# ACT issues the stores of the results itself; the loops over tiles are written out

### What does this kernel compute?

```python
def L0(x, edge_index, w_self, w_neigh, bias, gamma, beta):
    s, d = edge_index
    agg = segment_sum(x[s], d, num_segments=n) / maximum(cnt, 1.0)[:, None]
    h = x @ w_self.T + agg @ w_neigh.T + bias
    return relu(layer_norm(h) * gamma + beta)

def L1(x, edge_index, W_l, b_l, W_r, gamma, beta):
    h = layer_norm(x) * gamma + beta
    mean = segment_sum(h[src], dst, num_segments=n) / maximum(cnt, 1.0)[:, None]
    return relu(mean @ W_l.T + b_l + h @ W_r.T) + x

z   = layer_norm(x + L0(x, ...))      # eps 1e-5, no affine
out = layer_norm(z + L1(z, ...))
```

### What was edited?

ACT issues the two store pieces itself, right behind the activation that makes `zo`, after a wait for that activation's own semaphore. SP's two store functions go. A second part comes with it: the loops of PE, ACT, DVE and SP over the periods become Python loops, so that the program is written out for every tile, addresses and semaphore counts are constants, and the register-valued waits with their extra `sem_inc` on `s_tick` go. GpSimd's program is not changed.

```diff
-def over_periods(eng, period):
-    period(0, 0, 0, -1, True, False, False)
-    period(1, 1, 0, 0, True, True, False)
-    with eng.Fori(1, NT // 2 - 1) as i:
-        period(2 * i, 0, i, i - 1, True, True, True)
-        period(2 * i + 1, 1, i, i, True, True, True)
...
+def over_periods(period):
+
+    for t in range(NT + 2):
+        period(t, t % 2, t // 2, (t - 1) // 2, t < NT, 1 <= t <= NT, t >= 2)
...
-                def store(t, k, j):
-                    hold(sp, s_z, t + L * T + 1, s_tick)
-                    for first, count in PIECES:
-                        sp.dma_start((z1 if L == 0 else out)[bass.ds(t * PN + first, count), :],
-                                     zo[first:first + count, k, :]).then_inc(s_st[k], 16)
...
-                with sp.Fori(1, NT // 2) as i:
+                for i in range(1, NT // 2):
                     tile(2 * i, 0, i)
-                    store(2 * i - 2, 0, i - 1)
                     tile(2 * i + 1, 1, i)
-                    store(2 * i - 1, 1, i - 1)
-                store_last(NT - 2, 0)
-                store_last(NT - 1, 1)
...
                         wait(act, s_st[k], 32 * j + L * STORED)
                         act.activation(zo[0:PN, k, :], psH[0:PN, k, :], ACT.Identity, bias=shift[0:PN, :],
                                        scale=rstd1[0:PN, 0:1]).then_inc(s_z, 1)
+                        act.wait_ge(s_z, n + 1)
+                        for first, count in PIECES:
+                            act.dma_start((z1 if L == 0 else out)[t * PN + first:t * PN + first + count, :],
+                                          zo[first:first + count, k, :]).then_inc(s_st[k], 16)
...
-                over_periods(pe, period)
+                over_periods(period)
```

More of the change, by code:

```diff
@@ L712, in period @@
                             dense_step(t - 1, 1 - k, jp, c)
-                over_periods(act, period)
+                over_periods(period)
         @block.vector
@@ L970, in period @@
                                 v.tensor_tensor(bconst[0:PN, 1, :], psC[0:PN, 1, :], vec[0:PN, 3, :], ALU.add).then_inc(s_bconst, 1)
-                over_periods(v, period)
+                over_periods(period)
 def kernel(x, src, dst, L0_gnn_w_self, L0_gnn_w_neigh, L0_gnn_bias, L0_gnn_gamma, L0_gnn_beta,
```

### Where does the old version spend its time?

The page is one execution under the profiler, slowest core; times in us unless marked ns, Lnnn a source line. Parts: engine busy times, 40 slices in busy tenths (PEclk is TensorE's granted clock), DMA queues, the critical chain, the costliest instruction groups (busy, mean ns, idle before and its releaser), DMA issues.

```text
span 2043.9 us, 30989 instructions
## 1 busy us (share of the span) xinstructions
PE 1947.7 (95%) x6507; PEld 1050.3 (51%) x6507; DVE 1408.6 (69%) x2956; ACT 1138.9 (56%) x2112; POOL 1516.5 (74%) x1616
## 2 busy tenths in 40 slices
PE   5999999999999999999999999999999999999998
PEld 3655555555555555555544444444444444444444
DVE  6677777777777777777666666666666666666665
ACT  2555555555555555555555555555555555555555
POOL 6777777777777777777677777777777777777774
PEclk9999999999999999999999999999999999999999
DMA  8888888888888888888777777777777777777784
GB/s 278 268 247 250 251 245 252 244 255 244 253 246 251 248 248 252 244 254 244 228 226 230 240 231 238 233 237 235 235 239 231 239 231 239 232 238 236 234 239 147
DMA packets 182210, 491.19 MB, mean 240 GB/s; under 512 B 47549, under 2 KB 54077, under 8 KB 181794
## 3 DMA queue, kind: packets, MB, share of 16 engines
q0 software_dynamic: 128080, 419.94, 68.8%
q1 hardware_dynamic: 54098, 70.91, 10.4%
HBM read 465.12 MB, written 25.60 MB: 240 GB/s over the span
## 4 chain that ended last, share of the span: by engine, by line
DVE 24%; DMA 23%; PE 15%; ACT 15%; issue 12%; POOL 9%; DVEq 0%; POOLq 0%; SPq 0%; ACTq 0%
DVE low L865 17%; ACT high L631 15%; DMA rows<-x,ends 13%; DMA rows<-z,ends 10%; POOL rows L393 9%; PE psH L540 5%; DVE hot L813 5%; PE psA L525 4%; PE psA L521 3%; PE psA L522 2%; DVE psH L918 2%; DVEq L864 0%; DMA drow<-dst,rowi 0%; PE psX L589 0%; PE psA L534 0%
## 5 line engine op out<-in xcount | busy, mean ns | idle before, releaser
L865 DVE TENSOR_TENSOR low<-rows,high 128x512 fp32r<-128x512 f32 x1200 | 829.3, 692 | 589.3 <-ACT high L631 589.1
L631 ACT ACTIVATE high<-rows 128x512 fp32r<-128x512 f32 x1200 | 754.9, 630 | 859.5 <-DMA rows<-x,ends 428.2
L393 POOL DMA_INDIRECT rows<-x,ends x800 | 757.6, 947 | 251.0 <-DVE low L865 131.9
L393 POOL DMA_INDIRECT rows<-z,ends x784 | 741.7, 946 | 240.6 <-DVE low L865 120.9
L521 PE MATMUL psA<-high,hot 128*125 128x512 f32 x1200 | 620.0, 517 | 37.1 <-DVE low L865 24.7
L522 PE MATMUL psA<-low,hot 128*125 128x512 f32 x1200 | 474.3, 395 | 0.0
L525 PE MATMUL psA<-rows,hot 128*125 128x512 f32 x800 | 425.5, 613 | 0.0
L521 PEld LDWEIGHTS psA<-high,hot 128*125 128x125 f32 x1200 | 222.9, 186 | 386.9 <-DVE low L865 272.4
L540 PE MATMUL psH<-w,xT 128*125 128x512 f32 x800 | 407.8, 591 | 0.0
L540 PE MATMUL psH<-w,aT 128*125 128x512 f32 x800 | 407.5, 592 | 0.0
L518 PE MATMUL psC<-ones,hot 128*125 128x2 f32 x800 | 317.3, 397 | 5.7 <-DVE low L865 0.4
(11 more groups left out here) (109 smaller groups left out, 887.9 us busy)
## 6 DMA issues: line engine op xcount, KB each, us to landing
rows<-x,ends POOLq DMA_INDIRECT x800, 3.7
rows<-z,ends POOLq DMA_INDIRECT x784, 3.8
xT<-xcol SPq DMA_DIRECT2D x50, 250.0 KB, 4.0
xs<-x SPq DMA_DIRECT2D x50, 224.0 KB
z<-zo SPq DMA_DIRECT2D x50, 224.0 KB
xs<-z SPq DMA_DIRECT2D x50, 224.0 KB
out<-zo SPq DMA_DIRECT2D x50, 224.0 KB
w<-wT SPq DMA_DIRECT2D x2, 2048.0 KB, 10.4
```

Of the source, the lines that this page charges most:

```text
L393: pool.indirect_dma_start(rows[:, c, :], None, z1[0:LATE, :] if ahead else table[L], bass.IndirectOffsetOnAxis(ap=esrc[:, c:c + 1] if ahea ...
L631: act.activation(high[:, i % PARTS, :], rows[:, c, :], ACT.Copy).then_inc(s_high, 1)
L865: v.tensor_tensor(low[:, i % PARTS, :], rows[:, c, :], high[:, i % PARTS, :].bitcast(F32), ALU.subtract).then_inc(s_low, 1)
```

### How fast was the old version?

| | before |
|---|---|
| time, median of 3 runs (lowest to highest) | 2049.97 us (2049.17 to 2050.86) |
| profiled execution: its time, its span | 2045.72 us, 2043.9 us |
| PE busy | 1947.7 us (95%) x6507 |
| PE weight loads busy | 1050.3 us (51%) |
| DVE busy | 1408.6 us (69%) x2956 |
| ACT busy | 1138.9 us (56%) x2112 |
| POOL (GpSimd) busy | 1516.5 us (74%) x1616 |
| POOL indirect gathers | 800 of `x`, 784 and 16 of `z`; a mean of 947 and 946 ns for the two large groups |
| software queue (gathers) / hardware queue | 68.8% / 10.4% of the 16 DMA engines |
| instruction queues | 24 packets, 0.20 MB, and 8 packets, 0.13 MB |
| granted PE clock | 0.999 |

### Did it help?

Slower: a run takes 1.5% more time than it did.

The changed kernel takes 2079.43 us (median of 4 runs, 2078.02 to 2082.06) against 2050.4 us before (median of 4 runs, 2049.17 to 2050.86): a ratio of 1.0147, with a 95% interval of 1.0134 to 1.0159. It is 29 us, or 1.5%, slower.

A forecast was written before the change was run, and what follows sets the result against it. GpSimd's gathers were taken to bound the kernel, at 20.0 us per tile. The sum was 2050 + 0 for 100 tiles + 0 to 1 us at the edges, about 2050.5 us, range 2046 to 2058 us.

The forecast's parts named there:

- What bounds the kernel: GpSimd's gathers, 1.25 us apart (0.95 us descriptor making, 0.30 us between two), sixteen per tile: 20.0 us per tile.
- GpSimd's program stays as it is, so this term does not move: GpSimd's gathers over 100 tiles: 2000 us of a 2043.9 us span, unchanged because its program was already written out.
- The term of 2000 us: GpSimd's gathers: 20.0 us per tile over 100 tiles, predicted not to move.
- ACT's delay is caught up within two chunks: ACT, behind `zo`: store issues take about 1.1 us per tile, delay `high` of chunk 13, caught up within about two chunks.
- Written-out loops remove work from engines that wait anyway: Loops of PE, ACT, DVE, SP: writing them out removes branches and ticks from engines waiting for the gathers; 0 us summed.
- The strongest way to slower that was named: Four engines' program fetches: PE stalling, say, 0.2 us in each of 100 tiles gives 2070 us; slower overall had chance 0.20.
- The edges: Change of layers (POOL waits 6.67 and 2.10 us, read as waits for stores) and last period: 0 to 1 us together.

### Why was the prediction wrong?

The prediction was 2050.5 us, with a range of 2046 to 2058 us. The measured time was 2079.43 us. Below, `high` is the rounding that ScalarE (ACT) makes of each chunk of gathered rows, and `low = rows - high` the subtraction of VectorE (DVE) behind it.

- **What bounds the kernel: right.** It was read from the timeline that GpSimd's gathers set the pace, 0.95 us each with 0.30 us between two, so 20.0 us per tile. The loss is exactly there: GpSimd's busy time rose by 33.4 us in a profiled span that rose by 33.7 us, and a tile now takes 20.33 us (one gather starts at 626.30, and the same one of the next tile at 646.63).
- **"GpSimd's program stays as it is, so this term does not move": this step failed.** The prediction took the 0.95 us of a gather as fixed, whatever the other engines do. The term of 2000 us grew by some 28 us. The program stayed, the number and the order of its instructions stayed, but one of sixteen gathers per tile, in 89 of 100 tiles, went from 0.95 us to about 1.27 us. This is the main cause of the measured outcome: ACT's hold at its store issues (0.98 us) made VectorE run `low`, an instruction with two inputs from SBUF, across the start of a gather, and the gather waited until that `low` was nearly over. With the stores back on SP and the loops still written out, the kernel took 2047.32 us. With the stores on ACT as in the change and 0.41 us more of idle work behind them, which moved that `low` from 0.25 us ahead of the gather to 0.03 us behind it, it took 2048.75 us, and that gather was back to 0.95 us.
- **"ACT's delay is caught up within two chunks": about right as to ACT, whose `high` was back in step some two chunks later, but the conclusion that it costs nothing failed.** The hold was put at about 1.1 us and measured 0.98 us. The catching up is what did the damage: the instructions that normally keep a fixed distance to the gathers ran back to back for a moment and lost that distance. How long ACT takes mattered only through where they landed. With the stores on SyncE (SP) and ACT held by an idle activation in their place, for 0.82 us in place of 0.98 us, the gather took 1.11 us and the kernel 2063.04 us. With the change as it is and an idle activation of 8 columns behind the store issues, which held ACT 0.1 us longer, the gather took 1.35 us and the kernel 2083.98 us.
- **"Written-out loops remove work from engines that wait anyway": right by themselves.** The strongest way to slower that was named, fetches of the longer programs, did not come true: alone, with the stores on SP, they give a ratio of 1.000 (0.999 to 1.001). But they made ACT's hold at its store issues 0.26 us shorter than in the looped form, and that was enough: with loops kept and the stores on ACT the kernel took 2049.52 us, with loops written out 2079.43 us. Neither half costs anything alone.
- **The edges: a small term, sized too low.** Both waits at the change of layers are waits for stores, as read. The one before the second layer's first gather went from 6.67 us to 5.56 us, the one before its second tile's from 2.10 us to 4.21 us, and from the last gather of the first layer to the first of the second layer's second tile the time grew by 1.0 us. The two tiles behind that, in which one gather took 2.80 us beside four `low` in a row, grew by 1.6 us, of which 0.7 us is what any two tiles grew by. Together some 2 us, where 0 to 1 us was summed.

The Trainium skill, "SBUF — State Buffer", section "Who interferes with whom", states that a DVE instruction with two SBUF inputs contends with a GpSimd instruction that reads SBUF, that one with at most one SBUF input, outside the two-port modes, does not, and that the order of issue decides which of the two blocks. The traces agree on the first: a gather that begins while a `low` is under way ends later by the time that `low` still has to run, less 0.13 us. They agree on the second for the instructions with an input in PSUM: of 588 gathers that began within `hot` or an operation on `psH` none was longer than 0.96 us. On the third they agree in part. The gather took 0.95 us where it started 0.03 us ahead of `low`, but that `low` was not held by it either and took its usual 0.69 us. The same section tells of a probe in which `tensor_tensor` did not stall descriptor making. For this indirect gather it does, by up to 1.86 us. That the read which waits is the one of the index list is my inference; no run took the index list away.

### What carries over to other kernels?

When one engine paces a kernel, ask not only who waits for it but also what runs beside the start of each of its instructions. A delay elsewhere that is "caught up" changes that alignment, and the effect is not monotonic: the change cost 29 us, with an idle activation of 8 columns more on ACT it cost 37 us, and with one of 250 columns 1.7 us, which is within the noise. A group's mean (947 to 967 ns) looks harmless, so compare minimum, median and maximum, and look at what runs at the start of the long ones. Where GpSimd gathers bound the kernel, it is worth keeping VectorE's instructions with two SBUF inputs behind a gather's start. Here moving one 0.17 us instruction of VectorE to an earlier chunk gave back 11.5 us of the 29 us; a wait put in for the purpose was not tried.

### What did the runs show of the hardware?

- An indirect gather of 128 rows takes 0.94 to 0.96 us on GpSimd, with 0.30 us between two, for hundreds in a row. If a VectorE instruction with two SBUF inputs has been running for 0.05 us or more at its start, it is longer by that instruction's remaining time less 0.13 us (499 of 503 gathers within 0.01 us). Of several such instructions in a row it waits for the one under way, and in four cases at the start of the second layer it waited for the whole row (2.20 to 2.81 us). A cast with one input, from SBUF to SBUF, held one gather by the same rule (1.35 us). A `low` that begins during a gather is not held, it takes 0.69 us in the median.
- Two store issues from ACT behind a wait for its own result delayed ACT's next activation by 0.98 us with constant addresses and by 1.24 us with register addresses in a loop.
- The chain of waits was no guide to the limit. The chain that ended last had 24% on DVE and 23% on DMA before and 60% on PE after, while GpSimd's pace set both times and had 9% and 5% of the chain.
